# Moving the scaling of the plain experts' rows, and one weight load, in a two-layer transformer kernel

**Trace summary.** The page is one execution under the profiler, slowest core; times in us unless marked ns, Lnnn a source line. Parts: engine busy times, 40 slices in busy tenths (PEclk is TensorE's granted clock), DMA queues, the critical chain, the costliest instruction groups (busy, mean ns, idle before and its releaser), DMA issues. The chain is left out here.

```text
span 1935.5 us, 34744 instructions
## 1 busy us (share of the span) xinstructions
PE 1803.4 (93%) x12658; PEld 1174.7 (61%) x12658; DVE 1428.7 (74%) x2812; ACT 1123.6 (58%) x2228; POOL 516.7 (27%) x662
## 2 busy tenths in 40 slices
PE   8979999999999999799999979999999968999992
PEld 4545444444444444488888855555565557999992
DVE  7869999999999999276777555566576454666663
ACT  4634888888888888523322215455454523555554
POOL 5750000333000001132232112113424253444441
PEclk9976999999999999899999969999999888999996
DMA  4883844564435402113454265545555333556645
GB/s 167 288 247 44 128 77 95 132 145 120 79 60 81 81 21 78 46 48 109 138 172 138 77 212 126 135 107 145 139 149 138 112 120 111 147 151 154 151 87 185
DMA packets 146933, 238.98 MB, mean 123 GB/s; under 512 B 25690, under 2 KB 81531, under 8 KB 146785
## 3 DMA queue, kind: packets, MB, share of 16 engines
q1 hardware_dynamic: 113456, 171.48, 36.1%
q0 software_dynamic: 17216, 34.10, 7.0%
q10 hardware_dynamic: 16112, 31.46, 4.6%
HBM read 136.97 MB, written 96.60 MB: 121 GB/s over the span
## 5 line engine op out<-in xcount | busy, mean ns | idle before, releaser
L989 DVE TENSOR_REDUCE b_mx<-b_PM 128x1 f32<-128x512 f32 x1024 | 621.1, 688 | 22.1 <-PE b_PM L843 21.8
L965 ACT ACTIVATE b_probs<-b_PS 128x512 f32<-128x512 f32 x1000 | 524.1, 607 | 68.8 <-PE b_PS L897 53.7
L843 PE MATMUL b_PM<-b_kst,b_qst 48*128 48x512 f32 x888 | 281.2, 431 | 0.0
L2835 ACT ACTIVATE d_probs<-d_PS 128x512 f32<-128x512 f32 (+3 forms) x384 | 166.8, 497 | 188.0 <-PE d_PS L2738 176.5
L897 PE MATMUL b_PS<-b_qst,b_kst 50*128 50x512 f32 x744 | 256.8, 436 | 1.8
L2875 DVE TENSOR_REDUCE d_mx<-d_PM 128x2 f32<-128x1024 f32 (+1 forms) x192 | 180.1, 951 | 103.4 <-PE d_PM L2690 55.6
L897 PEld LDWEIGHTS b_PS<-b_qst,b_kst 50*128 50x128 f32 x744 | 120.4, 184 | 163.3 <-ACT b_probs L965 147.1
L2790 POOL TENSOR_SCALAR_AFFINE_SELECT d_probs<-d_probs 128x128 f32<-128x128 f32 x256 | 74.1, 303 | 273.9 <-ACT d_probs L2835 269.1
L869 PE MATMUL b_PO<-b_probs,x_v 128*32 128x384 f32 (+2 forms) x2048 | 145.2, 390 | 0.0
L843 PEld LDWEIGHTS b_PM<-b_kst,b_qst 48*128 48x128 f32 x888 | 141.9, 184 | 5.1
L869 PE MATMUL b_PO<-b_probs,b_vst 128*32 128x384 f32 (+3 forms) x1960 | 143.0, 397 | 1.0 <-ACT b_probs L965 0.9
(11 more groups left out here) (304 smaller groups left out, 3751.1 us busy)
## 6 DMA issues: line engine op xcount, KB each, us to landing
halves<-a_parts SPq DMA_DIRECT2D x7, 2048.0 KB, 8.7
qk<-c_halves ACTq DMA_DIRECT2D x7, 2048.0 KB
w_w<-L_ffn_fc1T SPq DMA_DIRECT2D x12, 1024.0 KB, 4.9
w_w<-L_ffn_fc2T SPq DMA_DIRECT2D x12, 1024.0 KB, 6.4
b_qst<-halves SPq DMA_DIRECT2D x72, 128.0 KB, 4.4
b_kst<-halves SPq DMA_DIRECT2D x72, 128.0 KB, 7.6
d_qst<-qk SPq DMA_DIRECT2D x36, 256.0 KB, 5.1
d_kst<-qk SPq DMA_DIRECT2D x36, 256.0 KB, 7.2
```

The lines of the kernel that those rows point to most:

```text
L843: mm = pe.matmul(PM[n % MBANKS][:], qst[buf][at, p, first:first + P], kst[buf][at, p, kh * BLK:(kh + 1) * BLK], start=True, stop=True)
L965: act.activation(probs[:, s % RING], score_bank(g, s)[:], ACT.Exp).then_inc(exped, 1)
L989: dve.tensor_reduce(mx[:, half, (r * PAIRS0 + p) * TPH + t, kh:kh + 1], PM[n % MBANKS][:], AX.X, ALU.max)\
L2835: act.activation(probs[:, s % RING, 0:w], PS[bank(s)][:, 0:w], ACT.Exp).then_inc(exped, 1)
```

**Timings so far.**

- median of 3 runs: 1937.26 us (1936.09 to 1946.14)
- profiled execution: time, span: 1937.26 us, 1935.5 us
- TensorE (PE) busy: 1803.4 us, 93%
- VectorE (DVE) busy: 1428.7 us, 74%
- ScalarE (ACT) busy: 1123.6 us, 58%
- GpSimd (POOL) busy: 516.7 us, 27%
- DMA: 238.98 MB, mean 123 GB/s

**Task.**

```python
xn = _rmsnorm(x_flat, norm_weight, EPS)
probs = jax.nn.softmax(xn @ router_weight.T + router_bias, axis=-1)
gate_vals, expert_idx = jax.lax.top_k(probs, TOP_K)
...
dispatch = jnp.zeros((E, CAP, Hd), x.dtype).at[e_flat, slot].add(contrib)
out_copy = dispatch[N_ZERO:N_ZERO + N_COPY]
out_const = jnp.broadcast_to(constant_vectors[:, None, :], (N_CONST, CAP, Hd))
dm = dispatch[MLP_START:]
h = jax.nn.gelu(jnp.einsum('ech,efh->ecf', dm, fc1_weight) + fc1_bias[:, None, :], approximate=False)
out_mlp = jnp.einsum('ecf,ehf->ech', h, fc2_weight) + fc2_bias[:, None, :]
expert_out = jnp.concatenate([out_zero, out_copy, out_const, out_mlp], axis=0)
combined = (expert_out[e_flat, slot] * w[:, None]).reshape(N, TOP_K, Hd).sum(axis=1)
out = combined / jnp.where(gate_sums > 0, gate_sums, 1.0)
x = _layernorm(x + out)   # the end of the layer
```

**Patch.** ScalarE's twelve scalings of plain tiles, which stood in threes behind the four scalings of MLP expert 0's answers, stand in one block behind the GELU of expert 1 and ahead of expert 2's copies. The hook `after_first` runs after two experts in place of one, for all engines that use it, so VectorE's plain destinations and the sync engine's plain loads move as well. The load of expert 0's down weights is issued in the last attention group in place of the one before it.

```diff
--- before.py
+++ after.py
@@ -2163,8 +2163,8 @@
 
         for i in range(2):
             body(0, i)
-            if after_first and i == 0:
-                after_first()
+        if after_first:
+            after_first()
         with eng.Fori(1, MLPS // 2) as e:
             for i in range(2):
                 body(e, i)
@@ -2266,22 +2266,20 @@
         down(MLPS - 1, (MLPS - 1) % 2, False)
 
     def scalar(act):
-        def scale_plain(t):
-            if t == 0:
-                act.wait_ge(plain_in, 16 * (PLAIN + E_MLP - E_CONST))
-                act.wait_ge(plain_ready, PLAIN)
-            for e in range(PLAIN):
-                answer = plain[:, e, t, 0:DIM]
-                act.activation(answer, answer if e == 0 else constant[:, e - 1], ACT.Copy,
-                               scale=plain_coef[:, e, t:t + 1]).then_inc(plain_scaled, 1)
-
         def scale(n, i):
 
             for t in range(ST):
                 act.wait_ge(y_done, n * ST + t + 1)
                 act.activation(y[:, i, t], y[:, i, t], ACT.Copy, scale=coef[:, i, t:t + 1]).then_inc(y_scaled, 1)
-                if isinstance(n, int) and n == 0:
-                    scale_plain(t)
+
+        def scale_plain():
+            act.wait_ge(plain_in, 16 * (PLAIN + E_MLP - E_CONST))
+            act.wait_ge(plain_ready, PLAIN)
+            for e in range(PLAIN):
+                for t in range(ST):
+                    answer = plain[:, e, t, 0:DIM]
+                    act.activation(answer, answer if e == 0 else constant[:, e - 1], ACT.Copy,
+                                   scale=plain_coef[:, e, t:t + 1]).then_inc(plain_scaled, 1)
 
         def body(s, i):
             n = s * 2 + i
@@ -2301,7 +2299,7 @@
                 act.activation(h_high[:, f], PH[f % 4][:], ACT.Gelu, bias=b1[:, i, f:f + 1]).then_inc(h_cut, 1)
 
         act.activation(warm[:], keep["const"][:, 0:1], ACT.Gelu)
-        over_experts(act, body)
+        over_experts(act, body, scale_plain)
         scale(MLPS - 1, (MLPS - 1) % 2)
 
     def gpsimd(pool):
@@ -2653,7 +2651,7 @@
                 if g == GROUPS - 3:
                     route.wait_sums_free(sp, BATCH - 2)
                     weights.load_up(sp, d, bass.ds(0, 1), 0)
-                if g == GROUPS - 2:
+                if g == GROUPS - 1:
                     route.wait_shares_free(sp, BATCH - 2)
                     weights.load_down(sp, d, bass.ds(0, 1), 0)
                 route.store_shares(sp, d, g, 0)
```

**Predicted.** The prediction took small sync-queue transfers to bound the end of attention and gapless TensorE work the experts. 1937.3 + 4.3 + 3.0 summed to 1944.6 us; it predicted 1944.3 us, range 1938.5 to 1949.

**Outcome.** Slower: a run takes 0.70% more time than it did.

| | before | after |
|---|---|---|
| median of 14 runs | 1938.06 us (1932.71 to 1951.47) | 1953.86 us (1945.49 to 1957.39) |
| ratio after / before | | 1.0070, 95% interval 1.0051 to 1.0089 |
| profiled execution's span | 1935.5 us | 1944.0 us |

The change makes the kernel slower by 0.70%, 13.6 us of 1938 (9.9 to 17.2). The profiled execution of the changed kernel took 1945.72 us, near the fastest of its runs, so the two spans are only 8.5 us apart.

What follows compares the result with a forecast made beforehand.

Steps and rivals of the forecast that it cites:

- a chance of 0.22: Whole kernel: the chance given to a result slower by over 0.5%, against 0.74 within 0.5% and 0.04 faster.
- 4.3 us at the end of attention: End of attention: the small store lands near 1559 in place of 1554.4, so everything behind comes about 4.3 us later.
- 3.0 us in the experts: Experts: VectorE's first `sums` for expert 1 ends at 1665.3, TensorE wants its bank at 1662.32, a 3.0 us stall.
- a chain of small transfers on the sync queue: End of attention: shares stored at 1549.69, loaded back at 1554.47; VectorE idles 9.35 us for them, projection and routing behind.
- the store land with the load's bias: End of attention: issued earlier, the bias landed after 8.4 us; the store behind it would land near 1559.
- it queues behind the load: Sync queue, end of attention: the small store may queue behind the 1 MB load and its bias, landing near 1559.
- The block of twelve scalings: Experts: twelve scalings, one every 0.40 us, take 4.8 us ahead of ScalarE's copies for expert 2, delaying VectorE's `sums`.
- neither old place gives anything back: Old places of load and scalings: the sync queue and TensorE waited for nothing there, so removal gives nothing.
- GpSimd's additions: Experts: GpSimd's additions start later but have idle time to catch up, so no cost is put on them.

**Why the prediction was right in direction and too small in size.**

The main cause of the measured loss, 0.70% or 13.6 us (9.9 to 17.2), is two new waits on the path that sets the end, the second of which also cost TensorE its clock. The prediction named both waits and their places, and foretold 7 us, 1944.3 us (its terms add up to 1944.6) with a range to 1949, and a chance of 0.22 for the loss of over 0.5% that came; the median was 1953.86. What failed is the size of its terms: 4.3 us at the end of attention, where the profiles show 5.9, and 3.0 us in the experts, where they show 6.6. The second lacked two parts, ScalarE's wait for coefficients that are now made late and TensorE's half clock behind a wait.

- **Where the time is bound at the end of attention.** The prediction said that a chain of small transfers on the sync queue binds there, and that the moved load, issued ahead of the store of the shares, delays all behind it. Right. With the load moved alone the kernel took 1942.02 us against 1935.75 (ratio 1.0031, 1.0014 to 1.0049), and the 4 KB store was down 8.85 us after its issue; with the whole load in its old place it was down after 4.8 us in all three profiles.
- **The size of that delay.** The prediction let the store land with the load's bias and put 4.3 us. It landed 1.5 us later than that, 9.55 us after its issue (4.8 us more than before), and went out 0.9 us later in its group, behind the load's two issues; the stretch from the last group to the experts grew by 5.9 us. The size was short by 1.6 us.
- **Why the store is late.** The prediction said that it queues behind the load. With only the 128 KB bias moved it was down after 4.99 us and the kernel was unchanged (ratio 1.0004, 0.9986 to 1.0023), so the 1 MB matrix is what counts. But with the load issued on ScalarE's queue the store still took 7.67 us (kernel ratio 1.0020, 0.9999 to 1.0040), so in these single profiles its order in the queue is the smaller part, and the larger part, 2.9 of the 4.1 to 4.8 us, comes from something else that the two transfers share. What that is was not isolated. By the Trainium skill, "DMA: Bandwidth & Descriptors", section "Queues, rings and completion order", the queues of the sync engine and of ScalarE each have one ring on each of the same 16 DMA engines, and an engine goes round its rings packet by packet. That a second queue helped only in part, 7.67 us between 4.8 and 9.55, fits with shared engines; no run here shows the turns themselves.
- **The block of twelve scalings.** The prediction counted 0.40 us for each, 4.8 us, ahead of ScalarE's copies for expert 2, of which 3.0 us would reach TensorE through VectorE's first answer tile of expert 1. Right, to 0.2 us: the block took 4.80 us, and with the scalings moved alone, and the coefficients made early as before, TensorE waited 2.8 us there.
- **The coefficients: the step that was missed.** The hook moves VectorE's plain destinations as well, behind its last operation for expert 1. The scalings need these coefficients, so ScalarE stood idle from 1658.54 to 1660.85 us, and TensorE's wait became 5.2 us. The prediction put no cost on that move and did not follow ScalarE's wait for `plain_ready`, which stands in the diff. It was worth 2.4 us: with the coefficients made early the wait was 2.8 us.
- **The clock: the second part that was missed.** The prediction priced a wait at its own length. TensorE had full clock up to the wait; in the 5.2 us of idling the granted clock fell, and most of the 24 products behind it ran at 1.2 GHz, 5.05 us in all in place of 2.88: 2.2 us more. After the shorter wait of 2.8 us it fell as well (4.63 us). With idle products put into the wait, the clock stayed at 1.00 and the same products took 3.12 us, which shows that the idling is the cause. The Trainium skill, in "TensorE: Matmul & The Clock Gate", section "What's actually happening", ties the clock to how busy the engine has recently been, with two levels, 1.2 and 2.4 GHz; the trace agrees, with 1.00 granted to a TensorE busy all through and 0.50 behind the wait. In all, the experts grew by 6.6 us where 3.0 were foretold.
- **What is given back.** The prediction said that neither old place gives anything back, since nothing waited there. No run shows the opposite: the two halves of the change measured alone, +6.0 us (2.7 to 9.5) for the load and +9.1 us (6.0 to 12.2) for the rest, make the whole loss of 13.6 us within the intervals. GpSimd's additions came later (it waited 16.8 us for the scalings) and, as foretold, had the slack for it: behind its one wait TensorE waited for nothing more that the profile shows, to the end.
- **What stays open.** At the end of attention half clock showed as well (the first 16 products of the projection took 6.01 us, the next 16 took 3.72), but with more idle products put there TensorE came to the projection 9 us after its data were ready, so what the half clock costs on that stretch is not known. The kernel before paid half clock later in the same stretch (eight products of one shape took 1.86 us at 1582, and 1.09 us after the change), and from the landing of the store to the first load of expert rows the two kernels are 0.2 us apart (58.3 and 58.5 us). In the six other profiles that part took 58.1 to 65.5 us, whatever place the load had, so the 5.9 us of this pair rest on the store's landing and on the timed +6.0 us of the load, and not on the length of a single stretch.

**What to carry to other kernels.**

A shared hook moves work on every engine that uses it: follow each semaphore from the moved producer to its moved consumer, since a block that is cheap at its place may now wait for its own inputs. Price a wait that is new to a busy TensorE at its length and the slow products behind it: here 2.8 us cost 1.8 more, and 5.2 us cost 2.2 more. Look where a large load falls against a chain of small dependent transfers, also when they have different queues: here a load of 1 MB ahead of a 4 KB store doubled the store's landing time from 4.8 to 9.55 us, and from the other queue it still made it 7.67.

**What the hardware showed that was not expected.**

- Equal code came to the same point at different times: the last attention group's first totals transfer went out between 1538.95 and 1547.90 us in the eight profiles, with stretches of half clock in some and not in others (0.66 mean in 20 us of one, 1.00 in the other). So 8.5 us between two single spans stood for 12.5 us in the stretches that the change touches.
- TensorE's fillers and projection behind the last attention group came one by one in some profiles, with waits of 0.3 to 1.1 us each that the profile puts down to "issue". With 33 more calls, 66 products, these waits lasted from 1565 to 1574 us and the kernel was no faster for them (1954.08 us, ratio 1.0092, 1.0059 to 1.0125, where the change without them has 1.0070, 1.0051 to 1.0089). Whether it was slower is not clear from these intervals, and the cause of the waits was not tried.
